# A decoder layer with eight experts: zero fills leave or change their place in the queue, the steps between the stages are reordered, and the row counts become one-pass matmuls

### What is the reference?

```python
# 1. lightning attention, 16 heads of 128, two heads to a pair, with decay
qkv = silu(x @ w_qkv)
o = lightning_attention(q, k, v, slope_rate)           # per head, causal, decaying
o = o * rsqrt(mean(o * o) + 1e-6) * rms_weight
x = layernorm(x + (sigmoid(x @ w_gate) * o) @ w_out)
# 2. cross attention, 16 heads of 16 in 4 groups, k = v = ctx (16 x 64 x 64)
probs = softmax(q @ k.T / 4)
x = layernorm(x + (probs @ v) @ Wc.T + bc)
# 3. eight experts of width 704, the two best of each row
probs = softmax(x @ Wg.T); topk_vals, topk_idx = top_k(probs, 2)
topk_vals = topk_vals / sum(topk_vals)
h = silu(x @ w1[e].T) * (x @ w3[e].T)                  # for each expert e
out = sum over e of combine[:, e] * (h @ w2[e].T)
x = layernorm(x + out)
```

### Which lines change?

- Queue: the zero fills of `acc`, `k_all` and `v_all` are no longer transfers. `acc` is written by a copy in the first pair's addition, and POOL clears `k_all` and `v_all` by memsets in steps 0 to 11. The eight fills of `x_sorted` (1 MB each) move from steps 16 to 30 to steps 1, 2, 3, 4, 5, 7, 11 and 15, and the three of `y_sorted` from steps 19, 23, 27 to behind the loads of the first three experts. The loads of `k_all` are one a step (10 to 25) where they were two (8 to 15).
- End of the attention stage: the last head's scaling of the output weights is done a step earlier, the last two chunk splits later; the last `attend` stands ahead of the next-to-last output product. Fewer `keep_busy` matmuls stand there.
- The mean square is followed by the residual and statistics of tile 0 ahead of the last addition of the output product, which stands after those of tile 1.
- Counts: `pick`, `sofar` and the two constant matrices are fp32r, so each count is a one-pass matmul. For the last three tiles the router's matmuls stand ahead of the counts, which use another bank.
- The last tile's second normalization is one DVE operation instead of one on POOL and one on ACT, and 2 instead of 8 `keep_busy` matmuls stand ahead of its transposes.
- Registers and tables: DVE, ACT and PE read their loop bounds and table entries elsewhere; the slots' order and the gate weights are made by DVE within the experts' stage 1 instead of ahead of all of them.

```diff
...
-        pick = sb("pick", [P, TT, 2, E])
-        sofar = sb("sofar", [P, TT + 1, 2, E])
+        pick = sb("pick", [P, TT, 2, E], F32R)
+        sofar = sb("sofar", [P, TT + 1, 2, E], F32R)
...
-        def expert_steps(eng, stage):
-            last = eng.value_load(steps[0:1, 0:1], min_val=MIN_TILES - 6, max_val=MAX_TILES - 5) + 3
-            even = eng.value_load(steps[0:1, 1:2], min_val=0, max_val=1)
+        def step_counts(eng):
+            return (eng.value_load(steps[0:1, 0:1], min_val=MIN_TILES - 6, max_val=MAX_TILES - 5) + 3,
+                    eng.value_load(steps[0:1, 1:2], min_val=0, max_val=1))
+        def expert_steps(eng, stage, counts):
             stage(-1, 1, False, True, False)
             stage(0, 0, True, True, False)
+            last, even = counts or step_counts(eng)
...
-                if n == 6:
-                    sp.dma_start(k_all[:, :, :, :].rearrange("p b f n -> p b (f n)"),
-                                 zero[:, None, :].to_broadcast([P, BATCHES, 2 * P])).then_inc(s_kz, 16)
-                    v_flat = v_all[:, :, :, :].rearrange("p b g n -> p (b g n)")
-                    sp.dma_start(v_flat.rearrange("p (c n) -> p c n", n=P),
-                                 zero[:, None, 0:P].to_broadcast([P, BATCHES * GROUPS * VW // P, P])
-                                 ).then_inc(s_vz, 16)
-                if n == 7:
+                if n == 8:
                     for hh in range(2):
                         sp.dma_start(ctx_rows[hh * SEQ:(hh + 1) * SEQ, :, :],
                                      d["ctx"].rearrange("(b t) d -> t b d", t=SEQ)).then_inc(s_cl, 16)
-                if 8 <= n < 16:
-                    r, hh = (n - 8) // 2, n % 2
-                    if n == 8:
-                        sp.wait_ge(s_kz, 16)
-                    for f in range(2):
-                        p0, g = r * ROWS + hh * HD, 2 * f + r // 2
-                        sp.dma_start(k_all[p0:p0 + HD, :, f, hh * SEQ:(hh + 1) * SEQ],
-                                     d["ctxT"][g * HD:(g + 1) * HD, :].rearrange("d (b t) -> d b t", t=SEQ)
-                                     ).then_inc(s_kl, 16)
-                if n == 16:
+                if 10 <= n < 26:
+                    r, hh, f = (n - 10) // 4, (n - 10) // 2 % 2, n % 2
+                    if n == 10:
+                        sp.wait_ge(s_kz, 8)
+                    p0, g = r * ROWS + hh * HD, 2 * f + r // 2
+                    sp.dma_start(k_all[p0:p0 + HD, :, f, hh * SEQ:(hh + 1) * SEQ],
+                                 d["ctxT"][g * HD:(g + 1) * HD, :].rearrange("d (b t) -> d b t", t=SEQ)
+                                 ).then_inc(s_kl, 16)
+                if n == 26:
                     sp.dma_start(x_rows[:, :, :], d["x"].rearrange("(t p) n -> p t n", p=P)).then_inc(s_xr, 16)
-                if n == 17:
...
+            FILL_STEPS = (1, 2, 3, 4, 5, 7, 11, 15)
...
-                if n >= 16 and n % 2 == 0:
-                    fill_x((n - 16) // 2)
-                if n in (19, 23, 27):
-                    t0 = 2 * (n - 19)
-                    fill_y(t0, t0 + 8)
+                if n in FILL_STEPS:
+                    fill_x(FILL_STEPS.index(n))
...
-            sp.dma_start(acc[:, :, :], zero[:, None, :].to_broadcast([P, TT, HID])).then_inc(s_zero, 16)
...
+            for t0 in range(0, MAX_TILES + 1, 8):
+                fill_y(t0, t0 + 8)
...
+            for n in range(STEPS):
+                add_squares(n, n % 4)
+                if n < 8:
+                    nc.gpsimd.memset(k_all[:, 2 * n:2 * n + 2, :, :], 0.0).then_inc(s_kz, 1)
+                elif n < 12:
+                    nc.gpsimd.memset(v_flat[:, (n - 8) * VQ:(n - 7) * VQ], 0.0).then_inc(s_vz, 1)
...
+                if rs is rs2 and q == TT - 1:
+                    return
...
-                    nc.vector.tensor_tensor(part, part, ps_y[b][:, :], ALU.add).then_inc(s_ya[b], 1)
+                    if isinstance(i, int) and i == 0:
+                        nc.vector.tensor_copy(part, ps_y[b][:, :]).then_inc(s_ya[b], 1)
+                    else:
+                        nc.vector.tensor_tensor(part, part, ps_y[b][:, :], ALU.add).then_inc(s_ya[b], 1)
...
-                    if not (first and s <= SKEW):
+                    if not (first and s <= SKEW) and not (last and s == 3):
                         chunk_low(it, s)
-                    if s == 3:
+                    if s == (2 if last else 3):
                         scale_out(it)
...
             gate(STEPS - 1, 3)
+            chunk_low(PAIRS - 1, 3)
             low(STEPS - 1, 3)
-            chunk_low(PAIRS, 0)
             add_out(PAIRS - 1, 0)
             dve.wait_ge(s_pms, 1)
             nc.vector.tensor_scalar(ms[:, :], ps_q[:, 0:TT], 1.0 / (H * D), EPS_RMS, ALU.mult, ALU.add
                                     ).then_inc(s_ms, 1)
-            add_out(PAIRS - 1, 1)
...
-                dve.wait_ge(s_ya[b], 2 * PAIRS)
-            dve.wait_ge(s_sth[0], 16 * (CHUNKS // 2))
-            dve.wait_ge(s_stl[0], 16 * (CHUNKS // 2))
+                dve.wait_ge(s_ya[b], 2 * PAIRS - 1)
...
+            def slots_of(q):
+                bank = ps_x1 if q < TT - 3 else ps_x
+                dve.wait_ge(s_cnt, q + 1)
+                for k in range(2):
+                    nc.vector.tensor_tensor_reduce(out=pos_of[:, q, k, :], in0=bank[:, E:2 * E],
+                                                   in1=pick[:, q, k, :].bitcast(F32), scale=1.0, scalar=0.0, op0=ALU.mult,
+                                                   op1=ALU.add, accum_out=slot_f[:, q, k:k + 1]).then_inc(s_pos, 1)
...
+                if p == CROSS_STEPS[0]:
+                    chunk_low(PAIRS, 0)
+                if p == CROSS_STEPS[1]:
+                    add_out(PAIRS - 1, 1)
+                    for b in range(2):
+                        dve.wait_ge(s_ya[b], 2 * PAIRS)
...
+                if has(p - 3) and not has(p):
+                    slots_of(p - 3)
...
+                if p == TT - 1:
+                    dve.wait_ge(s_e2, 2 * TT)
+                    nc.vector.tensor_scalar(x2[:, p, :], z2[p % 2][:, :], mv2[:, p, 0:1], rs2[:, p:p + 1],
+                                            ALU.subtract, ALU.mult).then_inc(s_x2e, 1)
...
-            ts1(row[:, :], row_f[:, :], float(E * T - P), None, ALU.min)
+            ts1(row[:, :], row_f[:, :], float(E * T - P), None, ALU.min).then_inc(s_row, 1)
...
+            bounds = step_counts(dve)
+            def order_and_weights():
+                dve.wait_ge(s_pos, 2 * TT)
...
+                if isinstance(i, int) and i == 1:
+                    order_and_weights()
+            expert_steps(dve, expert_stage, bounds)
...
             scores(STEPS - 1, 1)
+            pe.wait_ge(s_wl, 48)
+            pe.wait_ge(s_const, CONSTS)
+            keep_busy(1, ps_q[:, 0:HID], ones[:, :], wc[:, 0, :])
+            attend(STEPS - 1, 3, PAIRS - 1)
             out_product(PAIRS - 1, 0)
-            attend(STEPS - 1, 3, PAIRS - 1)
-            pe.wait_ge(s_wl, 48)
-            pe.wait_ge(s_const, 4)
-            keep_busy(6, ps_q[:, 0:HID], ones[:, :], wc[:, 0, :])
...
+            keep_busy(2, ps_s[:, 0:HID], ones[:, :], wc[:, 0, :])
...
+            def counts_of(q):
+                bank = ps_x1 if q < TT - 3 else ps_x
+                pe.wait_ge(s_both, q + 1)
+                if q < TT - 3:
+                    pe.wait_ge(s_at, q + 1)
+                else:
+                    pe.wait_ge(s_pos, 2 * q)
+                if q == TT - 1:
+                    pe.wait_ge(s_x2T, TT)
+                    for k in range(2):
+                        ins = mm(ps_s[:, 0:E], ones_r[:, :], sofar[:, TT, k, :], start=(k == 0), stop=(k == 1))
+                    ins.then_inc(s_tot, 1)
+                for n, (of, rows) in enumerate(((ones_r, sofar), (before_r, pick))):
+                    for k in range(2):
+                        ins = mm(bank[:, E:2 * E], of[:, :], rows[:, q, k, :], start=(n == 0 and k == 0),
+                                 stop=(n == 1 and k == 1))
+                ins.then_inc(s_cnt, 1)
...
-                    keep_busy(3, ps_x[:, 0:HID], ones[:, :], wc[:, 0, :])
+                    keep_busy(2, ps_s[:, 0:HID], ones[:, :], wc[:, 0, :])
...
-                if has(p - 3):
-                    q = p - 3
-                    pe.wait_ge(s_both, q + 1)
-                    pe.wait_ge(s_at, min(q + 1, TT))
-                    if q == TT - 1:
-                        pe.wait_ge(s_x2T, TT)
-                        for k in range(2):
-                            ins = mm(ps_s[:, 0:E], ones[:, :], sofar[:, TT, k, :], start=(k == 0), stop=(k == 1))
-                        ins.then_inc(s_tot, 1)
-                    for n, (of, rows) in enumerate(((ones, sofar), (before, pick))):
-                        for k in range(2):
-                            ins = mm(ps_x1[:, E:2 * E], of[:, :], rows[:, q, k, :], start=(n == 0 and k == 0),
```

(131 more changed lines are left out.)

19 lines of the change are left out of this document (2 added, 17 removed).

### What did one profiled run look like?

The page is one execution under the profiler, slowest core; times in us unless marked ns, Lnnn a source line. Parts: engine busy times, 40 slices in busy tenths (PEclk is TensorE's granted clock), DMA queues, the critical chain, the costliest instruction groups (busy, mean ns, idle before and its releaser), DMA issues.

```text
span 568.9 us, 11646 instructions
## 1 busy us (share of the span) xinstructions
PE 513.4 (90%) x4024; PEld 461.3 (81%) x4025; DVE 316.7 (56%) x622; ACT 224.9 (40%) x405; POOL 111.2 (20%) x159
## 2 busy tenths in 40 slices
PE   7999995999999999999979888997799999999920
PEld 7889895888888897888968666786799999999920
DVE  5374771674855748557474588746243344434346
ACT  4454542463454644546452365520222332222200
POOL 2010210210202112021022344663000000000264
PEclk9999997999999999999998999998799999999975
DMA  6537699795989997989883888111017588882133
GB/s 217 182 106 211 205 327 326 215 324 173 263 259 357 361 372 239 399 288 331 300 305 146 311 315 314 63 48 65 20 38 274 180 320 316 330 334 76 51 97 121
DMA packets 61051, 130.55 MB, mean 229 GB/s; under 512 B 11488, under 2 KB 35680, under 8 KB 61024
## 3 DMA queue, kind: packets, MB, share of 16 engines
q1 hardware_dynamic: 53440, 120.62, 61.2%
q10 hardware_dynamic: 6048, 5.38, 2.9%
q0 software_dynamic: 1536, 4.20, 2.3%
HBM read 72.92 MB, written 53.00 MB: 221 GB/s over the span
## 4 chain that ended last, share of the span: by engine, by line
PE 70%; DVE 11%; issue 6%; DMA 6%; ACT 3%; SPq 2%; POOL 2%; DVEq 0%; POOLq 0%; ACTq 0%
PE ps_qkgv L1223 16%; PE ps_qkgv L1470 14%; PE ps_y L1275 8%; PE ps_y L1495 8%; PE ps_qkgv L1235 7%; DMA wf_raw<-in_wf 4%; PE ps_o L1260 4%; DVE wf_l L913 2%; PE ps_s L1249 2%; PE ps_y L1360 2%; PE ps_s L1509 1%; PE ps_y L1207 1%; POOL v_all L768 1%; PE ps_y L1392 1%; SPq L351 1%
## 5 line engine op out<-in xcount | busy, mean ns | idle before, releaser
L705 POOL TENSOR_TENSOR sq_acc<-sq_acc,o_sq 128x512 f32<-128x512 f32 x30 | 44.8, 1492 | 229.5 <-ACT o_sq L525 220.1
L1223 PE MATMUL ps_qkgv<-xh,w_l 128*128 128x512 f32 x192 | 65.7, 423 | 0.0
L1223 PE MATMUL ps_qkgv<-xh,w_h 128*128 128x512 f32 x192 | 59.6, 391 | 1.1 <-ACT w_h L487 1.1
L1223 PE MATMUL ps_qkgv<-xl,w_h 128*128 128x512 f32 x192 | 59.9, 393 | 0.0
L913 DVE TENSOR_TENSOR wf_l<-wf_raw,wf_h 128x1162 fp32r<-128x1162 f32 x30 | 55.1, 1836 | 0.0
L866 DVE SCALAR_TENSOR_TENSOR go<-tg,ps_o 128x512 f32<-128x512 f32 x32 | 22.0, 688 | 56.6 <-issue 34.4
L538 ACT ACTIVATE wf_h<-wf_raw 128x1162 fp32r<-128x1162 f32 x30 | 35.3, 1176 | 34.3 <-DMA wf_raw<-in_wf 34.0
L883 DVE TENSOR_TENSOR acc<-acc,ps_y 128x512 f32<-128x512 f32 x32 | 21.9, 687 | 43.4 <-PE ps_y L1275 43.4
L1223 PEld LDWEIGHTS ps_qkgv<-xh,w_h 128*128 128x128 f32 x192 | 36.0, 188 | 9.6 <-ACT w_h L487 1.3
L1470 PE MATMUL ps_qkgv<-w_l,xt_h 128*128 x160 | 41.3, 340 | 2.2 <-DVE xt_l L1162 2.2
L1158 DVE TENSOR_TENSOR hid<-act_h,ps_qkgv 128x352 f32<-128x352 f32 x40 | 20.9, 522 | 40.0 <-ACT act_h L643 40.0
(11 more groups left out here) (221 smaller groups left out, 1125.6 us busy)
## 6 DMA issues: line engine op xcount, KB each, us to landing
wf_raw<-in_wf SPq DMA_DIRECT2D x30, 581.0 KB, 6.0
wf_hi<-wf_h SPq DMA_DIRECT2D x30, 581.0 KB, 7.1
wf_lo<-wf_l SPq DMA_DIRECT2D x30, 581.0 KB, 3.4
w_h<-wf_hi SPq DMA_DIRECT2D x32, 544.0 KB, 5.8
w_l<-wf_lo SPq DMA_DIRECT2D x32, 544.0 KB, 9.3
x_sorted<-zero SPq DMA_DIRECT2D x8, 1024.0 KB, 7.8
w_raw<-in_wa SPq DMA_DIRECT2D x16, 384.0 KB, 6.5
y_sorted<-zero SPq DMA_DIRECT2D x3, 1024.0 KB, 9.2
```

The source lines that it names most:

```text
L705: nc.gpsimd.tensor_tensor(half, half, o_sq[s % 2][:, :], ALU.add).then_inc(s_sqa, 1)
L1223: ins = mm(bank[:, :], w[:, k, which, :], x[:, k, toks], start=(i == 0), stop=(i == len(passes) - 1))
```

### How long did it take before?

| | us |
|---|---|
| median of 3 runs | 568.88 |
| lowest, highest | 568.77, 570.24 |
| the profiled execution's own time | 570.67 |
| its span | 568.9 |
| PE busy | 513.4 (90%) |
| DVE busy | 316.7 (56%) |
| ACT busy | 224.9 (40%) |
| POOL busy | 111.2 (20%) |

### What was predicted before the run?

TensorE was taken to bound the kernel (90% busy), so gains come only where PE idles, runs at half clock or executes filler. 7 + 10 + 5 + 2 = 24 us, so 568.9 becomes 545 us, range 537 to 555.

### What happened to the run time?

The edit saved 3.8% of the run time.

| | before | after |
|---|---|---|
| median, us | 568.83 | 547.43 |
| lowest to highest | 568.45 to 570.24 | 547.34 to 548.2 |
| span of the profiled execution | 568.9 | 545.6 |
| PE busy | 513.4 | 498.3 |
| DVE, ACT busy | 316.7, 224.9 | 317.3, 223.8 |

The ratio is 0.9623, 95% interval 0.9604 to 0.9641: 21.4 us faster. Each column has four executions. The spans of the two profiled executions differ by 23.3 us, more than the medians, because the profiled execution before was a long one (570.67 us, 1.8 above its median).

A forecast was written before the change was run, and what follows sets the result against it.

The forecast's parts named there:

- Queue: Steps 6 to 13: 4 MB of zero fills leave the queue and other fills spread out; 7 us of 9.5 gained.
- End of the attention stage: Scaling and a chunk split off PE's path, filler dropped, tile 0's residual early: 11 us, less about 1 given back.
- the counts: Middle tiles: shorter counts give an estimated 2 us.
- Router to experts: Last transpose to first expert matmul: filler goes, counts shrink, DVE work leaves the path: 6 us, less 1, so 5.
- Dropping filler: End of attention: filler dropped there, one of the reasons for the estimated 11 us, with no size of its own.
- DVE's delayed work: Start of the cross stage: delayed DVE work falls there and gives back about 1 us of the 11.
- The way to end slower: Steps 1 to 5: five 1 MB fills delay chunks, PE stalls, its clock halves: 575 us; slower 0.04.

### Why the prediction held, and where it missed

The prediction was 545 us in a range of 537 to 555; the kernel takes 547.43 us, 21.4 less than before (ratio 0.9623). The total came out within 2.4 us, and in part by luck: taken alone, the transfers gave 3.1 us less than forecast and the end of the attention stage 2.3 less, while the router's part gave 0.4 more in time and 2.9 more in its trace, with a gain that the forecast didn't have.

**Main cause.** PE's waits at the two seams between stages went. From the second output product of the seventh pair of heads (of eight) to the first cross values (the 32 matmuls that multiply a tile's weights in the cross attention with v) it was 47.89 us before and is 37.56 after. From the eighth tile's cross values to the second expert tile it was 35.13 and is 27.52. With the end of the attention stage reordered alone the kernel takes 561.97 us (ratio 0.9865); with only the counts, the router's end, the tables and the register reads changed, 561.79 us (0.987); with only the transfers changed, 566.01 us (0.9932). The product of the three ratios is 0.967, the whole change 0.9623, and the three intervals together are wider than that difference: within them the parts add up, and nothing shows that one needs another.

**Queue: forecast 7 us, measured 3.9.** The forecast took the idle time and the lower clock of steps 6 to 13, 9.5 us in one trace, and expected most of it back from transfers that leave the queue. The mechanism was right, the size was not. In the two traces from the first pair's second output product to the second pair's it was 43.1 us before (58.07 to 101.21) and is 36.9 after (58.33 to 95.18), 6.3 less. Two things shrank it. First, one trace was taken for the rule: idle time and clock of steps 6 to 13 add up to 9.5 us in it, and to 6.8, 6.1, 6.1 and 5.3 us in four others with the same code there; 2 us are left after the change. These five executions reached the seventh pair's first output product at 268.90, 268.64, 267.33, 266.27 and 266.04, and with the queue changed at 263.94 and 264.33, so the gain is about 3.3 us against their mean of 267.4. Second, some 1.2 us are given back later: from the third pair's first output product to the sixth's it is 109.0 us after (119.51 to 228.47) and 108.7 with only the transfers changed, where the six kernels with the fills in their old places take 107.3 to 107.9. In each of these pairs the chain goes through a split on DVE, a chunk's load and ACT, in the kernel after:

```profile
140.62 2.46 DVE wf_l L925
...
143.46 6.21 DMA wf_raw<-in_wf
...
150.78 0.58 ACT qT L512
...
151.89 1.69 PE ps_qkgv L1269 x12
```

Leaving out only the zero transfers of `acc`, `k_all` and `v_all`, with all other fills in place, gave 566.15 us (ratio 0.9933): removing the 4 MB is the whole gain. The new places of the other transfers brought nothing, and in the traces they are what the 1.2 us go with: this kernel took 107.6 us for the same stretch. Its equal time is no proof against that, as its cross stage lost 2.7 us to a stretch at half clock that the trace with all transfers changed didn't have. Which of the moved transfers makes the chunks late stays open: the fills of `x_sorted` and `y_sorted`, the loads of `k_all`, or those of `x_rows` and the cross stage's weights.

**End of the attention stage: forecast 11 less 1, measured 10.3 less 1.8 in the traces, 7.7 us in time.** The mechanism was right: the scaling of the output weights and a split off PE's path, `attend` ahead of a product, tile 0's residual ahead of the last addition. With all of it but the last addition left in its old place the ratio was 0.9917 (565.46 us) instead of 0.9865 (561.97 us): by the ratios the early residual is worth 3.0 us, though the two intervals overlap a little. In the traces it is 4.2 us to the first cross values, of which 1.5 are clock on an output product that stands ahead of the moved addition. Dropping filler was a reason in the forecast too, and that one failed: cutting the filler alone gained nothing (570.97 us, ratio 1.0019). The forecast named the wrong cause for what is given back. It was to be DVE's delayed work; it was the clock. From the first to the second cross values the kernel with only this part takes 7.72 us, against 5.83 before, and from there on the tiles take as long as before. Before, the half-clock stretch lay under an output product whose 24 matmuls took 4.60 us. After, that product runs in 2.98 us and the half clock falls on the first cross tiles, whose 32 matmuls take 1.86 us instead of 1.06. In the kernel after, busy time by stretch (its length; PE, PEld, DVE, ACT, POOL busy; clock, DMA share, GB/s):

```profile
301.00:309.00 8.00, 5.88 (x58) 4.28 (x56) 6.05 (x11) 4.05 (x7) 4.20 (x8) 1.00 0.58 207
309.00:318.00 9.00, 7.45 (x116) 6.01 (x116) 6.77 (x12) 3.89 (x9) 2.73 (x7) 0.62 0.94 379
```

**Router to experts: forecast 5 us and 2 for the counts, measured 7.4 in time, 9.9 in the trace of the kernel with that part alone, from the first cross values to its end.** That trace is of the fastest of its four executions (558.98 us, median 561.79). The counts gave 1.7 us. The way from the last cross values to the first expert matmul became 5.1 us shorter (26.51 to 21.40). The forecast had 6 less 1 there, but left out the clock behind it: the first expert's 24 matmuls took 6.59 us at a clock of 0.65 and now take 4.09 at 1.00, which is another 2.5 us. That isn't chance: from the first to the second expert tile the six kernels with the old order there take 8.35 to 8.66 us, the two with the new one 6.12 and 6.14. The rows, first before, then after:

```profile
401.00:409.00 8.00, 6.95 (x28) 6.72 (x29) 1.34 (x3) 1.47 (x4) 0.00 (x0) 0.65 0.04 13
```

```profile
380.00:386.00 6.00, 4.30 (x26) 4.05 (x26) 1.55 (x4) 2.49 (x4) 0.00 (x0) 1.00 0.08 23
```

After, the half clock falls under filler instead, ahead of the first tile's transpose:

```profile
368.00:376.00 8.00, 7.26 (x22) 6.07 (x22) 5.79 (x40) 0.00 (x0) 5.74 (x8) 0.57 0.27 96
```

What bounds the first expert now is no longer DVE. The first tile's load needs the table of rows, which DVE has ready at 373.94, and all scatters into `x_sorted`. These run one behind another on POOL until 375.22, and the last lands 2.4 us after its start at 374.26. The load is issued at 376.84, and the tile's transpose comes at 379.07:

```profile
372.98 0.97 POOL L748 DMA_INDIRECT x_sorted<-x,slot_of  x1 [0.28 <-POOL slot_of L743]
374.26 0.96 POOL L748 DMA_INDIRECT x_sorted<-x,slot_of  x1 [0.30 <-issue]
376.91 0.19 POOL L795 TENSOR_TENSOR seen<-ones 128x1 f32<-128x1 f32 x1 [1.70 <-DVE free_at L1137]
```

The filler in front of that transpose, 28 matmuls in 8.95 us, ends at 379.07 too. Whether less of it would let the first expert start earlier wasn't tried.

**The way to end slower did not come.** Five fills of 1 MB in steps 1 to 5 were to make every chunk late. The first pair's second output product stands at 58.33, as before (58.07): up to there the fills cost nothing.

### What carries over to other kernels?

Gains at the seams between stages are read from the chain, by where the first real matmul of the next stage stands, and here the parts that act on different seams added up. Price such a gain together with the clock behind it: the reordering gave 1.8 us back at one seam and earned 2.5 us more at the other. Take idle time that comes from late transfers from several executions: one trace showed 9.5 us here, four others 5.3 to 6.8. And read the traces where two times are equal: a lucky or unlucky stretch of clock can hide a difference of its size.

### What did the runs show of the hardware?

A stretch at half clock can come in one kernel and stay away in another at the same place of the same code. From the fifth to the sixth cross values the code is the same in the kernel before, in the one with only the zero transfers gone and in the one with the end of the attention stage reordered but for the last addition. The step took 7.12 us in the first (355.24 to 362.36) and 9.82 us in the others (347.87 to 357.69, and 346.46 to 356.28). The chains of the first two:

```profile
355.24 1.13 PE ps_y L1360 x32
362.36 1.12 PE ps_y L1360 x32
```

```profile
347.87 1.13 PE ps_y L1357 x32
357.69 1.06 PE ps_y L1357 x32
```

In the kernel with only the zero transfers gone, by stretch, where PE had been busy for 84% of the 8 us before the clock fell:

```profile
340.00:348.00 8.00, 6.73 (x98) 5.44 (x96) 6.26 (x21) 4.02 (x9) 3.39 (x7) 1.00 1.02 414
348.00:358.00 10.00, 10.00 (x112) 8.81 (x111) 5.63 (x19) 4.25 (x9) 5.79 (x12) 0.66 0.32 122
```

This alone moves a time by 2.7 us, near the size of the smaller parts of this change. The Trainium skill (TensorE: Matmul & The Clock Gate, What's actually happening) says that the number of slow matmuls at the start of one kernel varies from run to run. The traces here, one of each kernel, show a slow stretch in the middle that varies between kernels with the same code there.

The fp32r counts cost half of the fp32 ones. Before, and then after, in the chains:

```profile
348.77 1.00 PE ps_y L1392 x8
```

```profile
343.11 0.54 PE ps_y L1389 x4
```

The Trainium skill (FP8 and Floating Point Precision, TensorE Precision Notes) gives four passes for true fp32. With 8 columns to move, the traces show half as many instructions and 0.54 us for 1.00, not a quarter.
